# Group sums of ternary weights from a second weight copy, with magnitudes and signs on ScalarE and a third down bank

### Which function is being tuned?

```
xn = layernorm(x)                                   # x [4, 2048, 2048]
out = x + attention(xn) + ffn(xn)
# attention: linear attention, 64 heads of 32: relu(q), relu(k), v with a row of ones, w_proj
# ffn:
def ternary(w):                                     # groups of 64 along the input dimension
    wb = bf16(w).reshape(-1, 64)
    scale = clip(mean(abs(wb), axis=-1), 1e-8)
    return clip(round(wb / scale), -1, 1) * scale
h = square(relu(xn @ ternary(W_fc).T))              # 2048 -> 8192
ffn = rms_norm(h) @ ternary(W_proj).T               # 8192 -> 2048
```

### What was edited?

A second copy of both weight matrices (`wgd`) is passed in, laid out so that each partition holds 32 whole groups of 64 of a unit. GpSimd loads it for each unit from unit 3 on into one tile (`wg`), in turn with the raw tile, which has four buffers. VectorE sums magnitudes along the innermost axis of `wg`, directly into the 32 sums per partition that it had from a sum, a transpose and a second sum. ScalarE makes magnitudes (`ab`) of every unit's raw tile and then replaces the raw tile by its signs. VectorE compares magnitudes with the half scale, multiplies by the scale and by the signs: one compare and two products where there were two compares, a difference and a product. The ring of ternary tiles has four slots where it had five, VectorE works three units ahead in its program where it had four, only three units take their sums from TensorE, and the bank so freed becomes a third down bank. The order of the first units' work on all engines is arranged anew. On the host the second copy is made by a transpose of the weights.

```diff
 HID = 8192
 NCH = 8
 NUNIT = 16 * NCH
-RT = 5
+RT = 4
 RR = 4
 NF = 6
-NPS = 4
+NPS = 3
 NE = 3
 LN_EPS = 1e-5
 ATT_EPS = 1e-15
...
     xpt = din("xpt", [8, 128, 4 * 512])
     w1d = din("w1d", [64, 128, 16 * 128])
     w2d = din("w2d", [64, 128, 8 * 256])
+    wgd = din("wgd", [128, 128, 2048])
     wall = din("wall", [8, 4, 128, 8 * 512])
     cst = din("cst", [128, 5 * 128])
     bpd = din("bpd", [128, 19])
...
     hl = at("hl", [8, OWN], BF16, F0 + 81920)
     trn = [at(f"trn{i}", [2048], BF16, F0 + 98304 + 4096 * i) for i in range(RT)]
     raw = [at(f"raw{i}", [2048], BF16, (F0 + 118784 + 4096 * i) if i < 3 else F0 + 200192) for i in range(RR)]
-    pos = at("pos", [2048], BF16, F0 + 131072)
-    neg = at("neg", [2048], BF16, F0 + 135168)
-    s1 = at("s1", [256], F32, F0 + 139264)
-    s1t = at("s1t", [256], F32, F0 + 140288)
+    ab = [at(f"ab{i}", [2048], BF16, F0 + 131072 + 4096 * i) for i in range(2)]
+    wg = at("wg", [32, 64], BF16, F0 + 98304 + 4096 * RT)
     s4 = at("s4", [64], F32, F0 + 139264)
     s4b = at("s4b", [256], BF16, F0 + 139264 + 512)
     sc = at("sc", [256], BF16, F0 + 141312)
     hf = at("hf", [256], BF16, F0 + 141824)
-    nh = at("nh", [256], BF16, F0 + 142336)
     rt = [at(f"rt{i}", [512], F32, F0 + 142848 + 2048 * i) for i in range(2)]
     gt = [at(f"gt{i}", [512], F32, F0 + 146944 + 2048 * i) for i in range(2)]
     qt = [at(f"qt{i}", [512], F32, F0 + 151040 + 2048 * i) for i in range(2)]
...
     gs = [at(f"gs{i}", [512], F32, F0 + 163328 + 2048 * i) for i in range(2)]
     M0 = F0 + 167424
     xt = [at(f"xt{i}", [C], F32, M0 + 8192 * i) for i in range(4)]
-    ab = [at(f"ab{i}", [2048], BF16, F0 + 155136 + 4096 * i) for i in range(2)]
     rnb = at("rnb", [2, 2, 512], F32, M0 + 16384)
     dg = at("dg", [2, 2, 128], F32, M0 + 24576)
     xin = [at(f"xin{i}", [4, 512], F32, M0 + 8192 * i) for i in range(2)]
...
                 if u >= NUNIT:
                     return
                 if u >= RR:
-                    e.wait_ge(s_rf, u - RR + 1)
+                    e.wait_ge(s_trn, u - RR + 1)
                 c, i = divmod(u, 16)
                 src = w1d[8 * c + i, :, :] if i < 8 else w2d[8 * c + i - 8, :, :]
                 e.dma_start(out=raw[u % RR][:], in_=src).then_inc(s_raw[u % RR], 16)
+
+            def load_groups(u):
+                if u >= NUNIT:
+                    return
+                if u > NPS:
+                    e.wait_ge(s_red, u - NPS)
+                e.dma_start(out=wg[:].rearrange("p g t -> p (g t)"), in_=wgd[u, :, :]).then_inc(s_wg, 16)
 
             def add_q(n):
 
...
             for u in range(8, NUNIT):
-                load_raw(u + 6)
+                load_groups(u + 4)
+                load_raw(u + 5)
                 if is_up(u):
                     for n in up_groups(u):
                         add_q(n)
...
                 o, th = divmod(r32, 2)
                 u = 16 * c + 8 + o // 2
                 e.wait_ge(s_trn, u + 1)
-                if k >= 2:
-                    e.wait_ge(s_dne, k - 1)
+                if k >= 3:
+                    e.wait_ge(s_dne, k - 2)
                 w = trn[u % RT][:].rearrange("p (k t) -> p k t", k=8)
                 t = slice(512 * th, 512 * th + 512)
                 for j in range(8):
                     if r32 == 0:
                         e.wait_ge(s_lo, 16 * c + (2 * j + 2 if c else 16))
                     lhs = w[:, j, 128 * (o % 2):128 * (o % 2) + 128]
-                    e.matmul(pb[3 + k % 2][:], lhs, hh[:, j, t], start=(j == 0), stop=False)
-                    r = e.matmul(pb[3 + k % 2][:], lhs, hl[:, j, t], start=False, stop=(j == 7))
+                    e.matmul(pb[3 + k % 3][:], lhs, hh[:, j, t], start=(j == 0), stop=False)
+                    r = e.matmul(pb[3 + k % 3][:], lhs, hl[:, j, t], start=False, stop=(j == 7))
                 r.then_inc(s_dn, 1)
 
             transposes(0)
...
             up(1)
             transposes(6)
             transposes(7)
-            group_sums(3)
             up(2)
             up(3)
             up(4)
...
                 if is_up(u):
                     for h, n in enumerate(up_groups(u)):
                         up(n)
-                        if h == 0 and u - 1 in STU:
+                        if h == 1 and u - 1 in STU:
                             spread(STU[u - 1])
                 else:
                     for k in range(4):
                         down(32 * (u // 16) + 4 * (u % 16 - 8) + k)
-                        if k == 1 and u - 1 in STU:
+                        if k == 3 and u - 1 in STU:
                             spread(STU[u - 1])
                 if u == 123:
                     e.wait_ge(s_qa, len(UP))
...
 
                 a, n = quarters(u)
                 g = 4 if is_up(u) else 8
-                e.wait_ge(s_raw[u % RR], 16 * (u // RR + 1))
-                e.tensor_reduce(s1[:, 0:n], raw[u % RR][:].rearrange("p (k t) -> p t k", k=a),
-                                AXX, ALU.add, apply_absolute_value=True)
-                e.drain()
-                e.transpose(s1t[:, 0:n], s1[:, 0:n])
-                e.drain()
-                e.tensor_reduce(s4[:, 0:n // g], s1t[:, 0:n].rearrange("p (a g) -> p a g", g=g),
-                                AXX, ALU.add)
+                e.wait_ge(s_wg, 16 * (u + 1 - NPS))
+                e.tensor_reduce(s4[:, 0:32], wg[:], AXX, ALU.add, apply_absolute_value=True
+                                ).then_inc(s_red, 1)
                 e.drain()
                 e.tensor_scalar(s4b[:, 0:n].rearrange("p (a g) -> p a g", g=g),
                                 s4[:, 0:n // g].rearrange("p (a o) -> p a o", o=1).broadcast_to([128, n // g, g]),
...
                 def bc(t):
                     return t[:, 0:n].rearrange("p (o t) -> p o t", o=1).broadcast_to([128, a, n])
 
-                w = v(raw[u % RR])
+                w = v(ab[u % 2])
                 if u:
-
                     e.wait_ge(s_trn, u)
                 if u < NPS:
                     e.wait_ge(s_bs, u + 1)
...
                     group_scale(u)
                 e.drain()
                 e.tensor_scalar(hf[:, 0:n], sc[:, 0:n], 0.5, None, ALU.mult)
-                e.tensor_scalar(nh[:, 0:n], sc[:, 0:n], -0.5, None, ALU.mult)
                 e.drain()
-                e.tensor_tensor(v(pos), w, bc(hf), ALU.is_gt)
-                e.tensor_tensor(v(neg), w, bc(nh), ALU.is_lt).then_inc(s_rf, 1)
+                if u >= NPS:
+                    e.wait_ge(s_ab, u + 1)
+                e.tensor_tensor(w, w, bc(hf), ALU.is_gt)
                 if between:
                     between()
                 e.drain()
-                e.tensor_tensor(pos[:], pos[:], neg[:], ALU.subtract)
+                e.tensor_tensor(w, w, bc(sc), ALU.mult)
                 e.drain()
                 if u >= RT:
                     v0 = u - RT
...
                         e.wait_ge(s_up, max(up_groups(v0)) + 1)
                     else:
                         e.wait_ge(s_dn, 32 * (v0 // 16) + 4 * (v0 % 16 - 8) + 4)
-                e.tensor_tensor(v(trn[u % RT]), v(pos), bc(sc), ALU.mult).then_inc(s_trn, 1)
+                e.wait_ge(s_sn, u + 1)
+                e.tensor_tensor(trn[u % RT][:], ab[u % 2][:], raw[u % RR][:], ALU.mult).then_inc(s_trn, 1)
 
             def square_low(n):
                 c, i, th = UP[n]
...
             for u in range(8, NUNIT):
                 ns = up_groups(u) if is_up(u) else []
                 if u in STU:
...
                     scale(STU[u])
                     diagonals(STU[u])
                 if len(ns) == 2:
-                    ternary(u + 4, lambda n=ns[0]: square_low(n))
+                    ternary(u + 3, lambda n=ns[0]: square_low(n))
                     square_low(ns[1])
                 else:
-                    ternary(u + 4)
+                    ternary(u + 3)
                     for n in ns:
                         square_low(n)
                 if u >= 124:
...
                     e.copy(hi, b4(pb[x_bank(t, q)])).then_inc(s_lnh, 1)
 
             def magnitudes(u):
-                if u >= NPS:
+                if u >= NUNIT:
                     return
                 e.wait_ge(s_raw[u % RR], 16 * (u // RR + 1))
                 if u >= 2:
-                    e.wait_ge(s_bs, u - 1)
+                    e.wait_ge(s_trn, u - 1)
                 e.activation(ab[u % 2][:], raw[u % RR][:], ACT.Abs).then_inc(s_ab, 1)
+                e.drain()
+                e.activation(raw[u % RR][:], raw[u % RR][:], ACT.Sign).then_inc(s_sn, 1)
 
             def spread_out(h):
 
...
 
             def copy_out(k):
                 e.wait_ge(s_dn, k + 1)
-                if k == 0:
-                    e.wait_ge(s_bs, NPS)
                 if k >= 4:
                     e.wait_ge(s_acc[k % 4], 16 * (k // 4))
-                e.copy(stg[k % 4][:], pb[3 + k % 2][:]).then_inc(s_dne, 1)
+                e.copy(stg[k % 4][:], pb[3 + k % 3][:]).then_inc(s_dne, 1)
 
```

(91 more changed lines are left out.)

### What does the profiler show before the change?

One profiled execution on the slowest core, in us unless ns is written; L12 is line 12 of the kernel. 1 busy time (PEld: TensorE's weight loads), 2 busy tenths in 40 slices (PEclk: granted clock), 3 DMA queues, 4 the chain that ended last, 5 costly groups with the idle time before them and its releaser, 6 DMA issues.

```text
span 3773.7 us, 49090 instructions; the slowest of 8 cores (3753.9 to 3773.7 us)
## 1 busy us (share of the span) xinstructions
PE 3652.0 (97%) x17444; PEld 1686.7 (45%) x17444; DVE 2631.2 (70%) x2908; ACT 980.4 (26%) x1644; POOL 1050.1 (28%) x974
## 2 busy tenths in 40 slices
PE   6899899999999999999899999999999999999999
PEld 4344344444444444444344444444444444444444
DVE  7799999999799897979545645335545544656766
ACT  5312223232232322313122221122222122122221
POOL 1221255555554444453210000001200210211533
PEclk9999999999999999999999999999999999999999
DMA  6244773845638466482845452333433432444664
GB/s 157 34 119 110 161 132 76 140 88 107 125 75 133 92 104 108 86 134 50 180 111 218 164 186 113 139 135 112 162 144 126 165 145 106 160 163 163 223 215 167
DMA packets 127793, 502.66 MB, mean 133 GB/s; under 512 B 12992, under 2 KB 21184, under 8 KB 109632
## 3 DMA queue, kind: packets, MB, share of 16 engines
q1 hardware_dynamic: 69824, 350.59, 26.5%
q0 software_dynamic: 57728, 148.93, 23.4%
HBM read 436.55 MB, written 130.02 MB: 150 GB/s over the span
## 4 chain that ended last, share of the span: by engine, by line
PE 77%; DVEq 8%; DVE 7%; DMA 4%; issue 2%; ACT 1%; POOL 1%; ACTq 0%; SPq 0%; POOLq 0%
PE pb L1008 10%; PE pb L1007 10%; PE pb L1006 10%; PE pb L898 9%; PE pb L899 9%; PE pb L881 6%; PE pb L882 6%; PE pb L1010 4%; PE pb L1011 4%; PE pb L1012 4%; DVEq L1061 4%; DMA acc<-stg 3%; DVEq L1105 2%; DVE pos L1106 1%; DVE hl L1120 1%
## 5 line engine op out<-in xcount | busy, mean ns | idle before, releaser
L898 PE MATMUL pb<-hh,trn 128*128 128x512 bf16 x2048 | 782.9, 382 | 61.1 <-DVE hl L1120 39.0
L899 PE MATMUL pb<-hl,trn 128*128 128x512 bf16 x2048 | 782.5, 382 | 0.0
L881 PE MATMUL pb<-xnh,trn 128*128 128x512 bf16 x2048 | 777.3, 380 | 2.0 <-DVE trn L1114 1.2
L882 PE MATMUL pb<-xnl,trn 128*128 128x512 bf16 x2048 | 777.1, 379 | 0.0
L1006 PE MATMUL pb<-wo,xo 128*128 128x512 bf16 x1792 | 679.2, 379 | 0.0
L1007 PE MATMUL pb<-wo,xo 128*128 128x512 bf16 x1792 | 679.2, 379 | 0.0
L1008 PE MATMUL pb<-wo,xo 128*128 128x512 bf16 x1792 | 679.2, 379 | 0.0
L1059 DVE TENSOR_REDUCE s<-raw 128x256 f32<-128x2048 bf16 (+1 forms) x124 | 457.2, 3687 | 13.5 <-DVE trn L1114 9.3
L1467 ACT CAST wo<-wr 128x1024 bf16<-128x1024 f32 x192 | 200.7, 1045 | 620.2 <-DVEq L1151 166.5
L1010 PE MATMUL pb<-xo,wo 128*128 128x512 bf16 x896 | 341.7, 381 | 10.7 <-DVE wo L1162 9.7
L1448 ACT COPY stg<-pb 128x512 f32<-128x512 f32 x256 | 149.9, 585 | 751.5 <-PE pb L899 645.5
(11 more groups left out here) (163 smaller groups left out, 4362.2 us busy)
## 6 DMA issues: line engine op xcount, KB each, us to landing
xo<-xop SPq DMA_DIRECT2D x70, 2048.0 KB, 7.9
acc<-stg POOLq DMA_DIRECT2D x256, 256.0 KB, 6.8
wr<-wall SPq DMA_DIRECT2D x32, 2048.0 KB, 12.2
raw<-w1d POOLq DMA_DIRECT2D x64, 512.0 KB, 8.6
raw<-w2d POOLq DMA_DIRECT2D x64, 512.0 KB, 6.3
xo<-aop SPq DMA_DIRECT2D x14, 1536.0 KB, 8.3
xt<-xd SPq DMA_DIRECT2D x16, 1024.0 KB, 8.4
xop<-bgo SPq DMA_DIRECT2D x16, 1024.0 KB, 7.7
```

The source lines that it names most:

```text
L881: e.matmul(pb[n % 3][:], w[:, k, :], xnh[:, k, t], start=(k == 0), stop=False)
L882: r = e.matmul(pb[n % 3][:], w[:, k, :], xnl[:, k, t], start=False, stop=(k == 15))
L898: e.matmul(pb[3 + k % 2][:], lhs, hh[:, j, t], start=(j == 0), stop=False)
L899: r = e.matmul(pb[3 + k % 2][:], lhs, hl[:, j, t], start=False, stop=(j == 7))
```

### How fast was the old version?

| | before |
|---|---|
| median of 3 executions (lowest, highest) | 4126.39 us (3775.5, 4263.79) |
| the profiled execution, its own time | 3775.23 us |
| its span in the profile, slowest core (all cores 3753.9 to 3773.7) | 3773.7 us |
| TensorE matmul busy | 3652.0 us (97%) |
| VectorE, ScalarE, GpSimd busy | 2631.2, 980.4, 1050.1 us |
| first and last matmul of the feed-forward part | 51.5 us, 1920.9 us |
| software DMA queue (weights, adds into DRAM): MB, share of 16 engines' span | 148.93, 23.4% |
| hardware DMA queue: MB, share | 350.59, 26.5% |
| ScalarE's magnitude pass over one raw tile (4 of them) | 1.916 us |
| load of one raw tile (512 KB as it lands) of an up unit, of a down unit: issue to landing, median | 8.6 us, 6.3 us |

### Faster or slower?

The edit cost 0.71% of the run time.

The changed kernel is slower: 1.0071 times the kernel before (95% interval 1.0039 to 1.0104), some 27 us. Its executions took 3802.73, 3806.86 and 3807.66 us, the profiled one 3807.66 us, beside 3775.23 us for the profiled one before. A fourth took 4151.78 us with one die at a lower clock, as some executions of every kernel here do; the ratios leave such executions out. Beside the first four experiments the kernel before took 3792 to 3824 us (mean clock of the slowest core 0.97 to 0.98), otherwise 3775 to 3780 us (0.99). The forecast was 3745 us, with a range up to 3840 us: the time lies inside the range, on the wrong side of the kernel before.

A forecast was written before the change was run, and what follows sets the result against it. TensorE was taken to set the time in the first 1,920 us. Gains of 20 us (low halves), 12 us (copies) and 8 us (clock), less 10 us for the second load, gave 30 us under 3775.2: 3745 us, range 3700 to 3840.

The forecast's parts named there:

- What bounds the kernel: First 1,920 us: TensorE sets the time, waiting 39.0 us for low halves, 22.1 us for copies, 1.2 us for ternary tiles.
- VectorE's durations: Per unit: contiguous sum 2.2 us for 3.69 us, three wide passes for four; VectorE gives back about 2.9 us.
- 20 us from the low halves at the turns: Turns from up to down matmuls: of TensorE's 39.0 us waiting for VectorE's low halves of squares, 20 us go.
- 12 us off the waits for the copies, by the third bank: Down banks: of TensorE's 22.1 us waiting for ScalarE's copies, the third bank removes 12 us.
- 10 us for the second load: Software queue: a second load per unit raises the DMA share to 0.83 to 0.90; 10 us charged against the gains.
- 8 us of clock: Turns from up to down matmuls: 8 us of the time lost to a lower clock comes back.
- The way to slower that it named: Single group tile loads late, ternary tiles come 1 us late on 125 units: about 3870 us; slower by over 2%: 0.22.

The follow-up runs named there:

- the first four experiments: On the changed kernel: root moved ahead (3951 to 4403 us), an eighth of second-copy bytes (0.9974), group load behind adds (1.000), root and eighth together (0.9788).

### Why the prediction missed

**The outcome and its cause.** The change was forecast 30 us faster and came out 27 us slower (ratio 1.0071, 3803 to 3808 us). Two costs did it, and each alone is larger than the loss. The first is a ring of waits through four engines, each of which runs its program in order, in units 12 to 19: ScalarE's square root for the neighbour's statistics stood behind the unit's copies, VectorE's group sum behind the root's result, GpSimd's next group load behind the sum, and the adds into DRAM behind the load. With nothing but the root moved to the head of the unit the kernel took 3755 to 3764 us, 45 us less, and the first down stage went from 151.9 to 113.1 us. The second is the traffic of the second weight copy: with an eighth of its bytes and every wait kept, the kernel took 3766 us in the execution whose cores kept a mean clock of 0.987 to 0.989, as before the change, and that is 40 us less. With both undone it took 3719 to 3724 us. The two costs so add up (45 and 39 us make the 84 us), and without them the kernel is some 56 us under the one before.

**What bounds the kernel.** Right: TensorE sets the time, and only waits at turns and in down stages could be won. But the forecast took the waits of before as the whole field and asked only how they would shrink. The wait that came was a new one, of a kind that had cost TensorE nothing before: GpSimd's loads were released by compares that VectorE did two units earlier, and the group load is released by a sum in the current unit.

**VectorE's durations.** Right. The contiguous sum took 2.28 us (estimate 2.2, the strided one 3.69), and VectorE's busy time fell by 358 us, 2.8 us for each of 128 units where 2.9 was forecast. ScalarE's passes took 1.90 and 1.91 us as taken from its earlier pass. None of it decided the time.

**20 us from the low halves at the turns.** The waits fell by 13.7 us, from 39.0 to 25.3. The one at the first turn went from 14.1 to 2.9 us, as forecast; the ones around the second turn grew from 13.4 to 20.0 us. The ring was the larger part of that: with the root moved the waits there were 8.5 us on the same core, while an eighth of the bytes alone took them only from 16.0 to 14.3 us on another core. With both edits there were none.

**12 us off the waits for the copies, by the third bank.** This is the step that failed. It forecast that of the 22.1 us in which TensorE waited for ScalarE's copies 12 would go; they rose to 64.1 us, 31.5 us of it in the first down stage. The third bank lets TensorE run one group further ahead of the copies, but the copies themselves waited for staging tiles, whose adds GpSimd held back behind the group load: ScalarE's idle time for the adds to land went from 106.0 to 217.7 us up to 1,900 us of the span. The sum had no term for that wait. With the bank alone on the kernel before, the waits for the copies were 9.4 us and the time was some 7 us lower (one execution, no interval): the bank does part of what was claimed, and what was missed is what holds the copies.

**10 us for the second load.** Mis-sized by a factor of four: 40 us by the small loads in the changed kernel, and 39 us by the same edit with the root moved (3755 to 3764 us against 3719 to 3724 us, on two chips). The DMA share was foreseen to rise by 0.21, to 0.83 to 0.90. It rose from 0.58 on average (160 to 1,900 us) to 0.75 (160 to 1,950 us), with 0.91 at 410 to 520 us. What was not asked is what lands late then. The adds' median time from issue to landing, in the kernel before, after the change, with the root moved, and with both edits:

```profile
acc<-stg POOLq DMA_DIRECT2D x256, 256.0 KB, 6.8
```

```profile
acc<-stg POOLq DMA_DIRECT2D x256, 256.0 KB, 10.7
```

```profile
acc<-stg POOLq DMA_DIRECT2D x256, 256.0 KB, 11.9
```

```profile
acc<-stg POOLq DMA_DIRECT2D x256, 256.0 KB, 8.9
```

A raw tile of an up unit took 10.5 us instead of 8.6. The Trainium skill (DMA: Bandwidth & Descriptors, Issuing engines are not separate DMA queues) says that DMAs from different issuing engines end up on the same 16 DMA engines and interleave. The trace agrees: while SyncE stores 8 MB of activations, issued from 401 to 447 us, with medians of 20 and 25 us to landing, VectorE starts each of four group sums 9.3 to 12.0 us after its load was issued, and the median from issue to landing in the whole span is 7.0 us.

**8 us of clock.** The clock did not come back but went: in 190 to 300 us the mean granted clock fell from 0.98 to 0.91, with TensorE idle for part of that stretch, and with the root moved it was 0.99 in 175 to 290 us. Of the 38 us that the stage lost, 31.5 us are idle time and the rest, 6.5 us, is matmuls at the lower clock. The term was also read too large. It took 7 us at one turn, as the missing clock times the whole 90 us, of which 13 us were idle anyway. That down stage took 125.8 us against 110.5 us without a wait, and 13.3 us of the difference are idle time, which leaves 2 us for the clock.

**The first up stage.** It became 18 us shorter (121.4 against 139.4 us). Of this 11.2 us are the wait for the low halves at the first turn, which the forecast had. The other 7 us or so it left out; which part of the new order of the first units' work gave them was not run. About 7 us of what the root's move gave back lie in the second up stage, which took 119.6 us before, 119.4 us after the change and 112.7 us with the root moved, and so are no part of the change's loss.

**The way to slower that it named.** Near, but the mechanism was another. It feared that the ternary tiles would come late because the single group tile is loaded in order behind GpSimd's other work and lands after 8.6 us or more. It landed after 7.0 us in the median, and TensorE never waited for a ternary tile after the change. What hurt was the work behind the group load: with the load moved behind the adds the first down stage took 113.4 us, and the low halves came late instead (70.6 us of waits), so that the kernel took 3797 to 3807 us, hardly less than the change. The Trainium skill (DMA: Bandwidth & Descriptors, Anatomy of one DMA — SWDGE (gpsimd) path) says that DMA engines do not wait on semaphores, and that a DMA's wait is served by the sequencer that issues it. The trace agrees: GpSimd sat 20.61 us at one load's wait, while four tiles finished between 237 and 247 us stood ready for its adds.

**What stays open.** The bytes' cost can be split only roughly. Between the kernel with the root moved and the one with both edits, TensorE's waits for the copies (late adds) fell from a mean of 31 us to 15 us over the eight cores, and its waits for the low halves (late group loads) from 7 to 3 us; so the late adds are the larger part. A second group tile, or more staging tiles, was not tried. The two kernels with an eighth of the bytes take 28 of a partition's 32 group sums from an old unit's data, so their times show what the bytes cost and not what the change could reach.

### What carries over to other kernels?

When a DMA issue gets a new wait, follow the wait through every engine's program order back to the issuing engine, and look at what stands behind it in that queue: a ring that closes within one unit of work can stall TensorE although every engine is far from full. Give small operations that other engines wait for (here a square root of 0.28 us) the head of the unit. And price a doubled load by what else lands later (here the adds, after 10.7 us where it was 6.8), not by its own bytes. Read the slowest core: a size taken from the two fastest of four cores was too large.

### What did the runs show of the hardware?

- VectorE's sum over a bf16 tile of 128 x 2048 takes 2.28 us with the summed elements next to each other, into 32 sums per partition, and 3.69 us with them 128 or 256 elements apart, into 128 or 256 sums. Which of the two differences counts was not run.
- VectorE's compare of 2,048 bf16 elements per partition takes 1.23 us alone. On core 4 of the changed kernel all 78 compares that no f32 addition of GpSimd overlapped took that; the 50 that one overlapped took 2.08 us in the median and up to 5.5 us. The mean of all, 1.63 us up to 1,750 us of the span, hides this.
- In a stretch where all engines but one grew idler and the DMA share stayed the same (0.52 and 0.53), the time still grew by a third: here no busy share showed the ring of waits, and the longest waits of each engine (20.6 us, 23.1 us, 16.2 us) did.
